# A graph network's kernel: comparison operands and reciprocals of a norm moved between SBUF and PSUM

## The chip, the cores and the metric

The kernel runs on one core of a Trainium2 chip. The metric is the device time of one execution in microseconds (us). The engines that appear below are TensorE (PE), VectorE (DVE), ScalarE (ACT), GpSimd (POOL) and SyncE (SP). The queue of POOL issues the gathers, that of SP nearly all other transfers.

## What is computed

Two layers of a graph network over 12,500 nodes and 212,500 edges, in float32, each followed by a layer norm:

```
x_transformed = einsum('ni,rio->rno', x, weight)          # first layer: 8 relations
x = layernorm(x + segment_sum(x_transformed[type, col], row) + bias)

se = concatenate([x[row], edge_attr])                     # second layer, per edge
h = relu(group_norm(se @ W1a + b1a))                      # 256 columns, 8 groups
h = relu(group_norm(h @ W1b + b1b))                       # 128 columns, 8 groups
agg = segment_mean(h, col)
g = relu(group_norm(concatenate([x, agg]) @ W2a + b2a))   # per node
x = layernorm(x + g @ W2b + b2b)
```

A group norm here is (h - mean) * rsqrt(var + eps) in each of 8 groups of columns, and then a weight and a bias. The means are folded into the weights beforehand, so on the edges only squares, their sums, roots and reciprocals are left.

## The kernel before

The edges, padded to 1664 tiles of 128, are worked through in 416 quads of four tiles (`Q` = 416, `QT` = 4). There are four phases: tables (some 320 us), the first loop over the quads (`phase_edges0`), the second loop over them (`phase_edges1`), and the nodes (`phase_nodes2`). Each engine runs its own instruction stream, a software pipeline written out by hand (`pipeline`): in step s it does the stages of the quads s, s-1, s-2 and so on, each at its lag, and semaphores join the engines. Buffers have 2 (`RING`) or 4 (`DEEP`) slots.

**First loop.** For each quad POOL issues four indirect DMAs (L738), each of which gathers 128 rows of `y_table` into `vals`; it waits for the row numbers `y_idx`, which ACT copies (L869), and for a free one of four slots. DVE makes `picks` (L770), 4 x 256 columns of zeros and ones: a row of numbers, `k.iota`, is compared with each edge's place `k.src_rel`. PE multiplies `vals` by `picks` into `ps_span` (L830), and DVE adds that to the nodes' sums in `acc` (L785). For the second loop DVE also makes `hot` (L774 from `k.iota` and `k.rel`, L776 from `k.apart` and `k.step`), which is stored; PE multiplies the edge attributes (L609), ACT copies the products out of PSUM (L616), and SP stores them. Finished nodes are normed in between, one tile in four quads.

**Second loop.** For each quad POOL gathers four times 128 rows of `xa_table` (L1027). The order on DVE in one step is: sums of squares of the second norm, `ss_b` (L1158), and of the first, `ss_a` (L1164); the sum of gathered rows and edge products, `a` (L1171); one reciprocal (L1178) over both norms' roots, 64 columns of `sd`, which ACT has written (L1104 and L1117), into `rs`; then `norm_b` (L1184), the product of `psB` and its half of `rs`; then `norm_a` (L1190), the product of `a` and the other half. PE transposes `norm_a` (L1042) one step later, multiplies by the second weights (L1067, L1068), transposes `norm_b` and back (L1050, L1058) and sums by window (L1082, L1085). The step of ACT is: squares of `a`; the root `sd_b`; the first half of the relu `hT` (L1111); the root `sd_a`; the second half; and then the rest.

Each of these DVE instructions reads two inputs or one, and where they lie before the change is this: L770, L774, L776, L1171 and L1190 read both from SBUF; L785 and L1184 read one from PSUM and one from SBUF; L1158 and L1164 read one, from SBUF; L1178 reads `sd` from PSUM.

Of the kernel before, what the change touches and what calls it, by code (L numbers as in the profile page):

```python
# [536 lines left out]
def phase_edges0(nc, k):  # L537
# [5 lines left out]
    with ExitStack() as ctx:  # L543
# [219 lines left out]

        def vector_steps(dve, windowed):
            if windowed:
                for slot, at in spans(dve, SCALE):
                    if (q := at(0)) is not None:
                        if had(q, DEEP):
                            dve.wait_ge(spans_ready, q - (DEEP - 1))
                        nc.vector.tensor_tensor(picks[:, slot], k.iota[:].unsqueeze(1).broadcast_to((P, QT, SPAN)),  # L770
                                                spread(k.src_rel[:, bass.ds(q * QT, QT)], P, SPAN), ALU.is_equal).then_inc(picks_ready, 1)
                        if had(q, DEEP):
                            dve.wait_ge(hot_stored[slot], uses(q - DEEP, slot, 16, DEEP))
                        nc.vector.tensor_tensor(hot[:, slot, 0:QT * WIDTH].rearrange("p (j n) -> p j n", j=QT), k.iota[:, 0:WIDTH].unsqueeze(1).broadcast_to((P, QT, WIDTH)),  # L774
                                                spread(k.rel[:, bass.ds(q * QT, QT)], P, WIDTH), ALU.is_equal).then_inc(hot_ready, 1)
                        nc.vector.tensor_tensor(hot[:, slot, QT * WIDTH:HOT].unsqueeze(1), k.apart[:].unsqueeze(1), spread(k.step[:, bass.ds(q, 1)], P, WIDTH),  # L776
                                                ALU.is_equal).then_inc(hot_ready, 1)
                    if (q := at(SUM)) is not None:
                        firsts = [dve.value_load(k.src_first[0:1, bass.ds(q * PAIRS + j, 1)], min_val=0, max_val=NODES) for j in range(PAIRS)]
                        dve.wait_ge(spans_ready, q + 1)  # L780
                        for j in range(PAIRS):
                            if had(q, 1) or j > 0:
                                dve.wait_ge(added_up, q * PAIRS + j)
                            span = k.acc[:, bass.ds(firsts[j], SPAN)]
                            nc.vector.tensor_tensor(span, ps_span[:, at_slot(slot, SUM), j * SPAN:(j + 1) * SPAN], span, ALU.add).then_inc(added_up, 1)  # L785
                    if (i := tile_at(slot, at, VAR)) is not None:
                        sum_squares(dve, i)
                    if (i := tile_at(slot, at, SCALE)) is not None:
                        scale_node(dve, i)
                return  # L790
            for slot, at in quads(dve, KEYS):
                if (q := at(GATHER)) is not None:
                    s = at_slot(slot, GATHER)
                    if had(q, RING):
                        dve.wait_ge(gathered[s], uses(q - RING, s, 16 * QT))

                    nc.vector.scalar_tensor_tensor(out=y_idx[:, s, :], in0=k.dst_f[:, bass.ds(q * QT, QT)], scalar=float(R),
                                                   in1=k.type_i[:, bass.ds(q * QT, QT)], op0=ALU.mult, op1=ALU.add).then_inc(y_ready, 1)
                if (q := at(KEYS)) is not None:
                    s = at_slot(slot, KEYS)  # L800
                    dve.wait_ge(keys_in[s], uses(q, s, 16))
                    if had(q, RING):
                        dve.wait_ge(sum_ready, q - 1)
                    compare_keys(nc, keys[:, s, :], k.src_f, q, eq[:, s], eq_ready)
                    dve.wait_ge(eq_ready, q + 1)
                    if had(q, RING):
                        dve.wait_ge(added, (q - 1) * (16 * QT))
                    first_of_key(nc, dve, q, k.lower[:], eq[:, s], before[:], k.src_f, k.src_trash, dup[:], mixed[:],
                                 idx[:, s, :], found)
            for slot, at in pipeline(dve, Y_TILES, 0):  # L810
                t = at(0)
                dve.wait_ge(rows_turned, t + 1)
                nodes = k.acc[:, bass.ds(t * P, P)]
# [116 lines left out]
def phase_edges1(nc, k):  # L930
# [3 lines left out]
    with ExitStack() as ctx:  # L934
# [12 lines left out]
        hbT = sb("e1_hbT", [P, RING, QE], FP32)  # L947
        h = sb("e1_h", [P, RING, QT, SW], FP32)
        ss_a, ss_b = (sb(f"e1_{n}", [P, RING, QT * G], FP32) for n in ("ss_a", "ss_b"))
        rs = sb("e1_rs", [P, RING, 2, QT * G], FP32)  # L950
        hot = sb("e1_hot", [P, DEEP, HOT], FP32)
        window_sums = sb("e1_window_sums", [P, RING, SW], FP32)
        keys = sb("e1_keys", [P, RING, QE], I32)
# [5 lines left out]
        merged = sb("e1_merged", [P, RING, QT, SW], FP32)  # L959
        psT, psB, psM = pb("e1_psT", [P, 2, QT, P]), pb("e1_psB", [P, RING, QT, C]), pb("e1_psM", [P, QT * C])  # L960
        psN, psH = pb("e1_psN", [P, QT, P]), pb("e1_psH", [P, QT, C])
        sd = pb("e1_sd", [P, RING, 2, BANK // (2 * RING)])[:, :, :, 0:QT * G]
        S = {n: sem(f"e1_{n}_ready") for n in ("a", "sq_a", "ss_a", "sd_a", "rs", "norm_a", "t", "hT", "b", "sq_b", "ss_b", "sd_b", "norm_b",
                  "n", "hbT", "turned_back", "h", "eq", "found", "counted", "sum", "out", "ones")}
        idx_in = [sem(f"e1_idx_in{i}") for i in range(DEEP)]
        edge_a_in = [sem(f"e1_edge_a_in{i}") for i in range(DEEP)]
# [125 lines left out]
        def scalar_steps(act, windowed):  # L1092
            flat = lambda x: x.rearrange("p j c -> p (j c)")
            for slot, at in steps(act, MERGE):
# [5 lines left out]
                    nc.scalar.activation(sq_a[:, s, :], a[:, at_slot(slot, SQ_A, DEEP), :], ACT.Square).then_inc(S["sq_a"], 1)  # L1100
                if (q := at(GN_B)) is not None:
                    act.wait_ge(S["ss_b"], q + 1)
                    act.wait_ge(S["rs"], q + (GN_B - GN_A - 1))
                    nc.scalar.activation(sd[:, slot % RING, 1, :], ss_b[:, at_slot(slot, GN_B), :], ACT.Sqrt, bias=k.eps[:], scale=float(G) / C).then_inc(S["sd_b"], 1)  # L1104
                for half in range(2):
                    if (q := at(TURN)) is not None:
# [40 lines left out]
        def vector_steps(dve, windowed):  # L1147
# [3 lines left out]
            for slot, at in steps(dve, MERGE):  # L1151
# [13 lines left out]
                if (q := at(ADD)) is not None:  # L1165
# [3 lines left out]
                    if had(q, DEEP):  # L1169
                        dve.wait_ge(S["sq_a"], q - (DEEP - 1))  # L1170
                    nc.vector.tensor_tensor(a[:, s, :], edge_a[:, s, :], xa[:, s].rearrange("p j h -> p (j h)"), ALU.add).then_inc(S["a"], 1)  # L1171
                if of_a is not None or of_b is not None:
                    if of_a is not None:
                        dve.wait_ge(S["sd_a"], of_a + 1)
                    if of_b is not None:
                        dve.wait_ge(S["sd_b"], of_b + 1)
                    of = slice(0 if of_a is not None else 1, 2 if of_b is not None else 1)
                    nc.vector.reciprocal(rs[:, slot % RING, of, :], sd[:, slot % RING, of, :]).then_inc(S["rs"], 1)  # L1178
                    dve.wait_ge(S["rs"], of_a + 1 if of_a is not None else of_b + (GN_B - GN_A + 1))
                if (q := of_b) is not None:  # L1180
                    s = at_slot(slot, GN_B)
                    if had(q, RING):
                        dve.wait_ge(S["n"], q - 1)
                    nc.vector.tensor_tensor(groups(norm_b[:, s, :], QT * G), psB[:, s].rearrange("p j (g k) -> p (j g) k", g=G),  # L1184
                                            spread(rs[:, slot % RING, 1, :], P, C // G), ALU.mult).then_inc(S["norm_b"], 1)
                if (q := of_a) is not None:
                    s = at_slot(slot, GN_A)
                    if had(q, RING):
                        dve.wait_ge(S["t"], (q - 1) * 2)
                    nc.vector.tensor_tensor(groups(norm_a[:, s, :], QT * G), groups(a[:, at_slot(slot, GN_A, DEEP), :], QT * G),  # L1190
                                            spread(rs[:, slot % RING, 0, :], P, H // G), ALU.mult).then_inc(S["norm_a"], 1)
                if (q := at(EQ)) is not None and not windowed:
                    s = at_slot(slot, EQ)
                    if had(q, RING):
# [312 lines left out]
```

## Time and profile before

| | us |
|---|---|
| median of 3 executions | 5186.16 (5183.62 to 5208.49) |
| the profiled execution | 5186.69 |
| its span in the trace | 5184.9 |
| first loop: first to last gather issued | 340.69 to 2637.5 |
| second loop: first to last gather issued | 2682.88 to 4950.4 |

Of the span PE is busy for 86%, DVE for 72%, POOL for 71% and ACT for 53%. These shares are averages over loops with different limits, so each loop is read by itself: the busy time of each engine in a window, what its instructions waited for, and the length of single instructions. The profile counts an indirect DMA on POOL as busy from its start until its descriptors have been made, and not until the data has landed.

### The profile page before, as it was taken

The numbers are of one execution on the slowest core, as the hardware profiler recorded it, in microseconds if no ns is written. First come the engines' busy times: TensorE is split into PE (matmuls) and PEld (weight loads), VectorE is DVE, ScalarE is ACT, GpSimd is POOL, SyncE is SP. The second block draws the span as 40 slices with busy tenths as digits, with TensorE's granted clock in tenths as the row PEclk, the third lists the DMA queues.
The fourth block names the chain that finished last, engine by engine and source line by source line (L and its number), as shares of the span: only waits on it lengthen the run. The fifth ranks groups of instructions, "written<-read, shape, count | busy, mean of one in ns | idle before, by whom it ended". The sixth has DMA issues, their size and how long they took to land. (4 is left out here: it accounts for less than half of the span.)

```text
span 5184.9 us, 106510 instructions
## 1 busy us (share of the span) xinstructions
PE 4463.2 (86%) x26637; PEld 3620.0 (70%) x26637; DVE 3737.2 (72%) x5575; ACT 2766.9 (53%) x5406; POOL 3700.8 (71%) x3523
## 2 busy tenths in 40 slices
PE   6767777778877777877759999999999999999987
PEld 3345656556655566656638888888888888888866
DVE  8854444444444444444539999999999999999969
ACT  3322222222222222222228888888888888888855
POOL 4637777777777777777757777777777777777710
PEclk8889999999999999999979999999999999999999
DMA  5466777767777777777757777777777777777744
GB/s 215 163 224 221 222 230 232 237 222 239 239 230 231 238 229 243 235 232 231 244 180 218 230 231 230 228 227 230 230 230 228 228 230 230 230 229 227 230 149 157
DMA packets 597886, 1157.35 MB, mean 223 GB/s; under 512 B 162417, under 2 KB 335218, under 8 KB 597042
## 3 DMA queue, kind: packets, MB, share of 16 engines
q1 hardware_dynamic: 462114, 821.76, 48.0%
q0 software_dynamic: 134688, 328.18, 22.0%
q10 hardware_dynamic: 1008, 6.54, 0.3%
q8 instruction: 32, 0.52, 0.0%
q14 instruction: 44, 0.36, 0.0%
HBM read 759.57 MB, written 396.45 MB: 223 GB/s over the span
## 5 line engine op out<-in xcount | busy, mean ns | idle before, releaser
L738 POOL DMA_INDIRECT e_vals<-y_table,e_y_idx x1664 | 1789.9, 1076 | 521.4 <-issue 482.8
L1027 POOL DMA_INDIRECT e_xa<-xa_table,e_xa_idx x1664 | 1760.7, 1058 | 552.2 <-issue 494.4
L616 ACT COPY e_edge_a<-e_ps_a 128x1024 f32<-128x1024 f32 x416 | 421.0, 1012 | 1730.4 <-PE e_ps_a L609 1730.4
L830 PE MATMUL e_ps_span<-e_picks,e_vals 128*128 128x256 f32 x3328 | 899.1, 418 | 509.6 <-DMA e_vals<-y_table,e_y_idx 486.0
L830 PEld LDWEIGHTS e_ps_span<-e_picks,e_vals 128*128 128x128 f32 x3328 | 654.0, 204 | 718.1 <-issue 497.7
L785 DVE TENSOR_TENSOR acc<-e_ps_span,acc 128x256 f32 x832 | 353.6, 425 | 1070.1 <-PE e_ps_span L830 942.6
L609 PE MATMUL e_ps_a<-w1a_e,e_ea 128*128 128x256 f32 x3328 | 817.2, 390 | 15.5 <-DMA e_ea<-in_ea_T 15.5
L609 PEld LDWEIGHTS e_ps_a<-w1a_e,e_ea 128*128 128x128 f32 x3328 | 646.2, 199 | 147.8 <-issue 45.4
L1067 PE MATMUL e_psB<-w1b_c,e_hT 128*128 128x128 f32 x3328 | 688.1, 289 | 0.0
L1068 PE MATMUL e_psB<-w1b_c,e_hT 128*128 128x128 f32 x3328 | 645.4, 276 | 0.0
L1111 ACT ACTIVATE e_hT<-e_psT,gn1a 128x512 f32<-128x512 f32 x832 | 635.1, 763 | 3.6 <-PE e_psT L1042 3.3
L1067 PEld LDWEIGHTS e_psB<-w1b_c,e_hT 128*128 128x128 f32 x3328 | 504.7, 192 | 94.6 <-issue 94.6
L770 DVE TENSOR_TENSOR e_picks<-iota,src_rel 128x1024 f32<-128x1024 f32 x416 | 507.5, 1220 | 24.5 <-issue 24.4
L1171 DVE TENSOR_TENSOR e_a<-e_edge_a,e_xa 128x1024 f32<-128x1024 f32 x416 | 505.0, 1214 | 25.7 <-DMA e_xa<-xa_table,e_xa_idx 20.8
L1190 DVE TENSOR_TENSOR e_norm_a<-e_a,e_rs 128x1024 f32<-128x1024 f32 x416 | 518.1, 1245 | 0.1
L1068 PEld LDWEIGHTS e_psB<-w1b_c,e_hT 128*128 128x128 f32 x3328 | 507.1, 193 | 0.0
L1164 DVE TENSOR_REDUCE e_ss_a<-e_sq_a 128x32 f32<-128x1024 f32 x416 | 502.2, 1207 | 0.0
L1042 PE MATMUL e_psT<-eye,e_norm_a 128*128 128x128 f32 x3328 | 456.8, 281 | 42.8 <-DVE e_norm_a L1190 42.8
L1100 ACT ACTIVATE e_sq_a<-e_a 128x1024 f32<-128x1024 f32 x416 | 440.4, 1059 | 51.0 <-DVE e_a L1171 25.6
L1082 PE MATMUL e_psM<-e_h,e_hot 128*64 128x129 f32 x3328 | 457.9, 279 | 0.4 <-issue 0.4
L1042 PEld LDWEIGHTS e_psT<-eye,e_norm_a 128*128 128x128 f32 x3328 | 358.9, 141 | 116.7 <-issue 73.8
L1082 PEld LDWEIGHTS e_psM<-e_h,e_hot 128*64 128x64 f32 x3328 | 356.5, 136 | 50.5 <-issue 1.1
(208 smaller groups left out, 5787.6 us busy)
## 6 DMA issues: line engine op xcount, KB each, us to landing
edge_a<-e_edge_a SPq DMA_DIRECT2D x416, 512.0 KB
e_edge_a<-edge_a SPq DMA_DIRECT2D x416, 512.0 KB
e_ea<-in_ea_T SPq DMA_DIRECT2D x416, 256.0 KB, 3.0
hot<-e_hot SPq DMA_DIRECT2D x416, 160.0 KB
e_hot<-hot SPq DMA_DIRECT2D x416, 160.0 KB
y_table<-t_y SPq DMA_DIRECT2D x98, 512.0 KB, 2.8
e_vals<-y_table,e_y_idx POOLq DMA_INDIRECT x1664
e_xa<-xa_table,e_xa_idx POOLq DMA_INDIRECT x1664
```

What stands on the lines that cost most here:

```text
L609: last = nc.tensor.matmul(ps_a[:, j * H:(j + 1) * H], ea[:, slot, j * P:(j + 1) * P], k.w1a_e[:], start=True, stop=True)
L738: nc.gpsimd.indirect_dma_start(vals[:, slot, j, :], None, k.y.rearrange("n (r c) -> (n r) c", r=R), bass.IndirectOffsetOnAxis(ap=y_idx[:, ...
L770: nc.vector.tensor_tensor(picks[:, slot], k.iota[:].unsqueeze(1).broadcast_to((P, QT, SPAN)), spread(k.src_rel[:, bass.ds(q * QT, QT)], P, ...
L830: last = nc.tensor.matmul(ps_span[:, slot % RING, half * SPAN:(half + 1) * SPAN], vals[:, slot, j, :], picks[:, slot, j, :], start=j % PAI ...
L1027: nc.gpsimd.indirect_dma_start(xa[:, s, j, :], None, k.xa, bass.IndirectOffsetOnAxis(ap=xa_idx[:, s, j:j + 1], axis=0)).then_inc(gathered[ ...
L1042: last = nc.tensor.transpose(psT[:, half, j, :], norm_a[:, s, j * H + half * P:j * H + (half + 1) * P], k.eye[:])
L1067: nc.tensor.matmul(psB[:, s, j, :], hT[:, s, 0, j, :], k.w1b_c[:, 0, :], start=False, stop=False)
L1068: last = nc.tensor.matmul(psB[:, s, j, :], hT[:, s, 1, j, :], k.w1b_c[:, 1, :], start=False, stop=j == QT - 1)
L1082: last = nc.tensor.matmul(psM[0:WIDTH, 0:SW], hot[:, of, j * WIDTH:(j + 1) * WIDTH], h[:, s, j, :], start=j == 0, stop=j == QT - 1 and not ...
L1111: nc.scalar.activation(flat(hT[:, s, half]), flat(psT[:, half]), ACT.Relu, bias=k.gn1a[:, 1, half:half + 1], scale=k.gn1a[:, 0, half:half ...
L1171: nc.vector.tensor_tensor(a[:, s, :], edge_a[:, s, :], xa[:, s].rearrange("p j h -> p (j h)"), ALU.add).then_inc(S["a"], 1)
L1190: nc.vector.tensor_tensor(groups(norm_a[:, s, :], QT * G), groups(a[:, at_slot(slot, GN_A, DEEP), :], QT * G), spread(rs[:, slot % RING, 0 ...
```

## The change

In the first loop a new PSUM tile `ps_iota` takes a copy of `k.iota` (256 columns) and of `k.apart` (64 columns), made once before the loop. The three comparisons read it in place of the SBUF rows. Their other input and their output stay in SBUF.

In the second loop `sd` moves from PSUM to SBUF, and `rs` is split into two: `rs_b` in SBUF and `rs_a` in PSUM, in the bank that `sd` had. The one reciprocal of 64 columns becomes two of 32, each with a semaphore of its own, that of the second norm first. `norm_a` then reads `a` from SBUF and `rs_a` from PSUM, and `norm_b` reads `psB` from PSUM and `rs_b` from SBUF. The root `sd_b` on ACT waits only for the reciprocal of two quads earlier.

```diff
+        ps_iota = ctx.enter_context(nc.psum_tensor("e0_ps_iota", [P, BANK], FP32))
...
             if windowed:
+                nc.vector.tensor_copy(ps_iota[:, 0:SPAN], k.iota[:]).then_inc(iota_ready, 1)
+                nc.vector.tensor_copy(ps_iota[:, SPAN:SPAN + WIDTH], k.apart[:]).then_inc(iota_ready, 1)
+                dve.wait_ge(iota_ready, 2)
...
-                        nc.vector.tensor_tensor(picks[:, slot], k.iota[:].unsqueeze(1).broadcast_to((P, QT, SPAN)),
+                        nc.vector.tensor_tensor(picks[:, slot], ps_iota[:, 0:SPAN].unsqueeze(1).broadcast_to((P, QT, SPAN)),
...
-        rs = sb("e1_rs", [P, RING, 2, QT * G], FP32)
+        sd = sb("e1_sd", [P, RING, 2, QT * G], FP32)
+        rs_b = sb("e1_rs_b", [P, RING, QT * G], FP32)
...
-        sd = pb("e1_sd", [P, RING, 2, BANK // (2 * RING)])[:, :, :, 0:QT * G]
+        rs_a = pb("e1_rs_a", [P, RING, BANK // RING])[:, :, 0:QT * G]
...
-                    act.wait_ge(S["rs"], q + (GN_B - GN_A - 1))
+                    if had(q, RING):
+                        act.wait_ge(S["rs_b"], q - 1)
...
-                    of = slice(0 if of_a is not None else 1, 2 if of_b is not None else 1)
-                    nc.vector.reciprocal(rs[:, slot % RING, of, :], sd[:, slot % RING, of, :]).then_inc(S["rs"], 1)
-                    dve.wait_ge(S["rs"], of_a + 1 if of_a is not None else of_b + (GN_B - GN_A + 1))
...
+                    dve.wait_ge(S["sd_b"], q + 1)
+                    nc.vector.reciprocal(rs_b[:, s, :], sd[:, slot % RING, 1, :]).then_inc(S["rs_b"], 1)
...
+                    dve.wait_ge(S["sd_a"], q + 1)
+                    nc.vector.reciprocal(rs_a[:, s, :], sd[:, slot % RING, 0, :]).then_inc(S["rs"], 1)
...
-                                            spread(rs[:, slot % RING, 0, :], P, H // G), ALU.mult).then_inc(S["norm_a"], 1)
+                                            spread(rs_a[:, s, :], P, H // G), ALU.mult).then_inc(S["norm_a"], 1)
```

On DVE at the entry of the first loop stood, before, the comparisons of the first quads, one after another:

```order
L531 COMPARE_AND_BRANCH
L770 TENSOR_TENSOR e_picks<-iota,src_rel 128x1024
L774 TENSOR_TENSOR e_hot<-iota,rel 128x256
L776 TENSOR_TENSOR e_hot<-apart,step 128x64
L770 TENSOR_TENSOR e_picks<-iota,src_rel 128x1024
```

In the changed kernel, at the same place on DVE:

```order
L531 COMPARE_AND_BRANCH
L768 COPY e_ps_iota<-iota 128x256
L769 COPY e_ps_iota<-apart 128x64
L775 TENSOR_TENSOR e_picks<-e_ps_iota,src_rel 128x1024 [waits e0_iota]
L779 TENSOR_TENSOR e_hot<-e_ps_iota,rel 128x256
L781 TENSOR_TENSOR e_hot<-e_ps_iota,step 128x64
```

Two copies came in ahead of the first comparison, once for the whole loop, and the comparisons read `e_ps_iota`.

On DVE in the second loop, one whole step of the pipeline stood before like this (in brackets the semaphores that the instruction waits for):

```order
L1158 TENSOR_REDUCE e_ss_b<-e_sq_b 128x32 [waits e1_sd_b_ready,e1_sq_b_ready]
L1164 TENSOR_REDUCE e_ss_a<-e_sq_a 128x32 [waits e1_sd_a_ready,e1_sq_a_ready]
L1171 TENSOR_TENSOR e_a<-e_edge_a,e_xa 128x1024 [waits e1_sq_a_ready,e1_gathered3,e1_edge_a_in3]
L1178 RECIPROCAL e_rs<-e_sd 128x64 [waits e1_sd_b_ready,e1_sd_a_ready]
L1184 TENSOR_TENSOR e_norm_b<-e_psB,e_rs 128x512 [waits e1_n_ready,e1_rs_ready]
L1190 TENSOR_TENSOR e_norm_a<-e_a,e_rs 128x1024 [waits e1_t_ready]
```

In the changed kernel the same step on DVE is:

```order
L1165 TENSOR_REDUCE e_ss_b<-e_sq_b 128x32 [waits e1_sd_b_ready,e1_sq_b_ready]
L1171 TENSOR_REDUCE e_ss_a<-e_sq_a 128x32 [waits e1_sd_a_ready,e1_sq_a_ready]
L1178 TENSOR_TENSOR e_a<-e_edge_a,e_xa 128x1024 [waits e1_sq_a_ready,e1_gathered3,e1_edge_a_in3]
L1182 RECIPROCAL e_rs_b<-e_sd 128x32 [waits e1_sd_b_ready]
L1186 RECIPROCAL e_rs_a<-e_sd 128x32 [waits e1_sd_a_ready]
L1192 TENSOR_TENSOR e_norm_b<-e_psB,e_rs_b 128x512 [waits e1_n_ready,e1_rs_b_ready]
L1199 TENSOR_TENSOR e_norm_a<-e_a,e_rs_a 128x1024 [waits e1_t_ready,e1_rs_ready]
```

The reciprocal of the second norm no longer waits for the root of the first, and one instruction more stands in the step; nothing else changed its place.

## Rows read from the trace of the kernel before

**Rows 1.** Windows: from:to, length, then busy time by engine, PE's clock, DMA share.
```profile
1000.00:2000.00 1000.00, 784.30 (x3160) 602.65 (x3161) 481.66 (x1038) 254.42 (x588) 779.71 (x723) 0.95 0.72 234
...
4000.00:5000.00 1000.00, 988.39 (x7802) 863.67 (x7802) 944.03 (x1076) 848.19 (x1625) 737.70 (x699) 1.00 0.73 220
```

**Rows 2.** Waits, 1000 to 2000 us: total us, times, longest us.
```profile
POOL e_vals L738 <- issue: 209.7, 688, 0.3
PE e_ps_span L830 <- DMA e_vals<-y_table,e_y_idx: 206.1, 113, 4.1
...
POOL e_vals L738 <- PE e_ps_span L830: 5.5, 18, 0.3
POOL e_vals L738 <- ACT e_y_idx L869: 5.2, 17, 0.3
```

**Rows 3.** Groups by form, first loop (340 to 2640 us): busy us, mean ns, idle before.
```profile
L738 POOL DMA_INDIRECT e_vals<-y_table,e_y_idx x1664 | 1789.9, 1076 | 521.4 <-issue 482.8 <-ACT e_y_idx L869 26.3 <-PE e_ps_span L830 12.2
...
L785 DVE TENSOR_TENSOR acc<-e_ps_span,acc 128x256 f32 x830 | 352.8, 425 | 1064.5 <-PE e_ps_span L830 937.1 <-issue 69.6 <-DVE acc L785 0.5
L774 DVE TENSOR_TENSOR e_hot<-iota,rel 128x256 f32<-128x256 f32 x413 | 174.7, 423 | 112.8 <-DMA hot<-e_hot 111.7
```

**Rows 4.** Timeline of the first loop, 1500 to 1518 us: start, length, instruction.
```profile
1504.43 0.95 POOL L738 DMA_INDIRECT e_vals<-y_table,e_y_idx  x1 [0.30 <-issue]
...
1504.54 0.99 DVE L785 TENSOR_TENSOR acc<-e_ps_span,acc 128x256 f32 x2 [5.67 <-PE e_ps_span L830]
1505.44 1.21 DVE L770 TENSOR_TENSOR e_picks<-iota,src_rel 128x1024 f32<-128x1024 f32 x1
1505.69 1.79 POOL L738 DMA_INDIRECT e_vals<-y_table,e_y_idx  x1 [0.30 <-issue]
```

**Rows 5.** Timeline of POOL at the first loop's end, past the last comparison.
```profile
2630.30 0.95 POOL L738 DMA_INDIRECT e_vals<-y_table,e_y_idx  x1 [0.31 <-issue]
...
2636.57 0.95 POOL L738 DMA_INDIRECT e_vals<-y_table,e_y_idx  x1 [0.30 <-issue]
```

**Rows 6.** Timeline of the second loop, 4000 to 4012 us, POOL and DVE.
```profile
4000.61 0.69 DVE L1158 TENSOR_REDUCE e_ss_b<-e_sq_b 128x32 f32<-128x512 f32 x1
...
4001.21 1.21 DVE L1164 TENSOR_REDUCE e_ss_a<-e_sq_a 128x32 f32<-128x1024 f32 x1
...
4001.89 0.95 POOL L1027 DMA_INDIRECT e_xa<-xa_table,e_xa_idx  x1 [0.30 <-issue]
...
4002.34 1.22 DVE L1171 TENSOR_TENSOR e_a<-e_edge_a,e_xa 128x1024 f32<-128x1024 f32 x1
...
4003.14 1.24 POOL L1027 DMA_INDIRECT e_xa<-xa_table,e_xa_idx  x1 [0.30 <-issue]
...
4003.61 0.56 DVE L1178 RECIPROCAL e_rs<-e_sd 128x64 f32<-128x64 f32 x1
...
4004.20 0.69 DVE L1184 TENSOR_TENSOR e_norm_b<-e_psB,e_rs 128x512 f32<-128x512 f32 x1
...
4009.42 0.56 DVE L1178 RECIPROCAL e_rs<-e_sd 128x64 f32<-128x64 f32 x1 [0.33 <-ACT e_sd L1117]
```

**Rows 7.** Timeline of the second loop, PE alone, once a quad.
```profile
3999.87 1.10 PE L1082 MATMUL e_psM<-e_h,e_hot 128*64 128x129 f32 x8
...
4005.32 1.10 PE L1082 MATMUL e_psM<-e_h,e_hot 128*64 128x129 f32 x8
```

**Rows 8.** Waits of PE, 2700 to 4900 us.
```profile
PE e_psT L1042 <- DVE e_norm_a L1190: 42.8, 11, 30.2
```

**Rows 9.** Groups by form, second loop (2683 to 4951 us).
```profile
L1190 DVE TENSOR_TENSOR e_norm_a<-e_a,e_rs 128x1024 f32<-128x1024 f32 x412 | 513.2, 1246 | 0.1
...
L1117 ACT ACTIVATE e_sd<-e_ss_a,eps 128x32 f32<-128x32 f32 x413 | 114.8, 278 | 0.6
...
L1178 DVE RECIPROCAL e_rs<-e_sd 128x32 f32<-128x32 f32 x3 | 1.1, 350 | 0.0
```

**Rows 10.** Groups by form among the nodes (5000 to 5185 us).
```profile
L1333 ACT ACTIVATE n_sd<-n_ss,eps 128x32 f32<-128x32 f32 x14 | 4.5, 321 | 9.8 <-DVE n_ss L1376 9.8
```

More of the change, by code:

```diff
@@ L581, in phase_edges0 @@
         hot_ready, hot_stored = sem("e0_hot_ready"), [sem(f"e0_hot_stored{i}") for i in range(DEEP)]
+        iota_ready = sem("e0_iota")
         node_ready, centred, squared, var_ready, sd_ready, reciprocal = (
@@ L773, in vector_steps @@
                             dve.wait_ge(hot_stored[slot], uses(q - DEEP, slot, 16, DEEP))
-                        nc.vector.tensor_tensor(hot[:, slot, 0:QT * WIDTH].rearrange("p (j n) -> p j n", j=QT), k.iota[:, 0:WIDTH].unsqueeze(1).broadcast_to((P, QT, WIDTH)),
+                        nc.vector.tensor_tensor(hot[:, slot, 0:QT * WIDTH].rearrange("p (j n) -> p j n", j=QT), ps_iota[:, 0:WIDTH].unsqueeze(1).broadcast_to((P, QT, WIDTH)),
                                                 spread(k.rel[:, bass.ds(q * QT, QT)], P, WIDTH), ALU.is_equal).then_inc(hot_ready, 1)
-                        nc.vector.tensor_tensor(hot[:, slot, QT * WIDTH:HOT].unsqueeze(1), k.apart[:].unsqueeze(1), spread(k.step[:, bass.ds(q, 1)], P, WIDTH),
+                        nc.vector.tensor_tensor(hot[:, slot, QT * WIDTH:HOT].unsqueeze(1), ps_iota[:, SPAN:SPAN + WIDTH].unsqueeze(1), spread(k.step[:, bass.ds(q, 1)], P, WIDTH),
                                                 ALU.is_equal).then_inc(hot_ready, 1)
@@ L961, in phase_edges1 @@
         psN, psH = pb("e1_psN", [P, QT, P]), pb("e1_psH", [P, QT, C])
-        sd = pb("e1_sd", [P, RING, 2, BANK // (2 * RING)])[:, :, :, 0:QT * G]
-        S = {n: sem(f"e1_{n}_ready") for n in ("a", "sq_a", "ss_a", "sd_a", "rs", "norm_a", "t", "hT", "b", "sq_b", "ss_b", "sd_b", "norm_b",
+        rs_a = pb("e1_rs_a", [P, RING, BANK // RING])[:, :, 0:QT * G]
+        S = {n: sem(f"e1_{n}_ready") for n in ("a", "sq_a", "ss_a", "sd_a", "rs", "rs_b", "norm_a", "t", "hT", "b", "sq_b", "ss_b", "sd_b", "norm_b",
                   "n", "hbT", "turned_back", "h", "eq", "found", "counted", "sum", "out", "ones")}
@@ L1171, in vector_steps @@
                     nc.vector.tensor_tensor(a[:, s, :], edge_a[:, s, :], xa[:, s].rearrange("p j h -> p (j h)"), ALU.add).then_inc(S["a"], 1)
[L1172 to L1176, printed above, removed]
-                    of = slice(0 if of_a is not None else 1, 2 if of_b is not None else 1)
-                    nc.vector.reciprocal(rs[:, slot % RING, of, :], sd[:, slot % RING, of, :]).then_inc(S["rs"], 1)
-                    dve.wait_ge(S["rs"], of_a + 1 if of_a is not None else of_b + (GN_B - GN_A + 1))
                 if (q := of_b) is not None:
                     s = at_slot(slot, GN_B)
+                    dve.wait_ge(S["sd_b"], q + 1)
+                    nc.vector.reciprocal(rs_b[:, s, :], sd[:, slot % RING, 1, :]).then_inc(S["rs_b"], 1)
+                if (q := of_a) is not None:
+                    s = at_slot(slot, GN_A)
+                    dve.wait_ge(S["sd_a"], q + 1)
+                    nc.vector.reciprocal(rs_a[:, s, :], sd[:, slot % RING, 0, :]).then_inc(S["rs"], 1)
+                if (q := of_b) is not None:
+                    s = at_slot(slot, GN_B)
+                    dve.wait_ge(S["rs_b"], q + 1)
                     if had(q, RING):
@@ L1184, in vector_steps @@
                     nc.vector.tensor_tensor(groups(norm_b[:, s, :], QT * G), psB[:, s].rearrange("p j (g k) -> p (j g) k", g=G),
-                                            spread(rs[:, slot % RING, 1, :], P, C // G), ALU.mult).then_inc(S["norm_b"], 1)
+                                            spread(rs_b[:, s, :], P, C // G), ALU.mult).then_inc(S["norm_b"], 1)
                 if (q := of_a) is not None:
                     s = at_slot(slot, GN_A)
+                    dve.wait_ge(S["rs"], q + 1)
                     if had(q, RING):
```

## Prediction, on record before the result

> **What bounds the kernel now.** I read the windows first, loop by loop, then the waits, then the timeline. In a window of 1000 us of the first loop POOL issues 723 gathers [rows 1], which is 180.75 quads, so a quad takes 5.53 us. POOL is busy for 779.7 us of it, and the waits give 209.7 us more as "issue", 0.3 us before each gather [rows 2]: together 99% of the window. What it waits for beyond that, a slot from PE or a number from ACT, is put down with 5.5 and 5.2 us, never over 0.3 at a time, which is the same fixed gap under another name. So POOL's stream of gathers sets the pace of the first loop. The others have room: PE is busy for 784.3 / 180.75 = 4.34 us a quad, DVE for 2.66, ACT for 1.41, and the DMA engines' share of 0.72 is 3.98 us. PE waits 206.1 us for gathers to land [rows 2]: it waits behind POOL.
>
> Now the gathers themselves. One takes 0.95 us in most rows, and 1076 ns in the mean [rows 3]. The timeline shows which ones are longer [rows 4]. That at 1505.69 took 1.79 us: DVE had started `picks` at 1505.44 and ended it at 1506.65, and the gather ended at 1507.48, 0.83 us later.  So it looks as if the gather stood still until the running `picks` was done, and then did the rest of its work. That at 1504.43 ran beside `acc` (L785), an addition of the same kind but with one of its inputs in PSUM, and took the plain 0.95. Past the last comparison, gathers come every 1.25 us: from 2630.30 to 2636.57 five intervals in 6.27 us, all of 0.95 with 0.30 between [rows 5]. In the second loop it is the same: the gather at 4003.14, in the middle of `a` (L1171, both inputs in SBUF, ended at 4003.56), took 1.24 and ended 0.82 us after it [rows 6]. What holds a gather up is a DVE instruction with both inputs in SBUF.
>
> The second loop is another case. PE is busy for 988 of 1000 us at full clock [rows 1]; the same group of matmuls starts at 3999.87 and 4005.32, 5.45 us apart [rows 7]; and all of PE's waits in 2200 us come to 42.8, of which one of 30.2 is the filling of the pipeline [rows 8]. PE sets the pace. POOL follows it, although it never seems to wait either: whatever it is ahead, it loses by standing behind `a`. DVE with 944 of 1000 us is second.
>
> **The change, part by part.** First loop: all three comparisons get one input from PSUM and become instructions of the kind of `acc`. If that frees the gathers, 1664 of them take 0.95 us: 1789.9 - 1664 x 0.95 = 1789.9 - 1580.8 = 209.1 us less on the engine that sets the pace, or 5.02 us a quad in place of 5.53. What is late next: PE needs 4.34, so it keeps 0.7 us of room a quad; the DMA engines go from a share of 0.72 to 0.72 x 5.53 / 5.02 = 0.79; DVE and ACT are far off. PE's longest wait for a gather is 4.1 us [rows 2], and POOL may be four quads, 20 us, ahead of PE, so single late transfers are caught. I take the full 209 and, for the range, 30 us less for waits that show up when three of four engines have less room.
>
> Whether the comparisons cost more from PSUM: 256 columns took 425 ns with one input in PSUM and 423 with both in SBUF [rows 3]. So nothing; and were it 0.1 us each, DVE's 2.66 us a quad of 5.02 would hide it. The two copies and their wait before the loop: copies of 256 and 64 columns by the price of the comparisons of that width, 0.42 + 0.22, once, while PE waits for its first gather: 0 to 0.6 us.
>
> Second loop: PE's work isn't touched, so nothing is gained by freeing POOL from `norm_a`. The question is whether DVE stays under 5.45 us a quad. It is busy for 944.0 / 183.5 = 5.14 (window over 5.45). The one reciprocal runs 0.56 us, and `norm_b` starts 0.59 after it started [rows 6], since it waits for the result. Two of 32 columns take 350 ns each (the only such form in this loop [rows 9]): 0.70 us if nothing overlaps, 0.54 if each overlaps the next by 0.08 as neighbours on DVE do (`ss_b` starts at 4000.61, runs 0.69, and `ss_a` starts at 4001.21). That is -0.05 to +0.11 us. I take +0.05. Where DVE waited 0.33 us for the root `sd_a` (4009.42), the first of the two now fills the wait. `norm_a` takes 1246 ns in the mean against 1.22 for `a`; its excess is the same collision seen from the other side, and should go: -0.03. DVE comes to 5.1 to 5.25, under 5.45. Writing `sd` into SBUF costs ACT 321 in place of 278 ns [rows 9, 10], twice a quad, +0.09 on 848 / 183.5 = 4.62: hidden too. ACT's looser wait costs nothing. The new wait of `norm_a` for `rs_a` was already one for `rs`. So 0 for this loop.
>
> What no row shows is a read from PSUM in which one value is repeated 32 times, as `norm_a` will read `rs_a`. The nearest rows are `norm_b`, whose input from PSUM is read straight at 0.69 us for 512 columns, no dearer than `ss_b` (0.69), and the same repetition from SBUF. Its bounds: 0, and, if each value were fetched anew at half speed, another 1.07 us on `norm_a`. I take 0, by the nearest row.
>
> The Trainium skill's page "SBUF — State Buffer", section "Who interferes with whom", says that a VectorE instruction with two SBUF inputs contends with a GpSimd instruction that reads SBUF, but infers that descriptor generation needs the write side of the shared port and so isn't held by a `tensor_tensor`. By the first half the gain is the one above; by the second `picks` would hold nothing, and the change would give 5187 us. This trace sides with the first half: 1.79 us beside `picks`, and 1.24 beside `a`.
>
> The page "Perfetto Trace Analysis", section "Optimizing Scalar/DVE Operations", has a DVE instruction's access overhead at about 60 ns on SBUF and 125 on PSUM. An estimate by it would put 65 ns on `norm_a` and bring DVE to about 5.3 us a quad, still under PE. The trace, with 425 against 423 ns, doesn't show the difference.
>
> The sum: the profiled execution took 5186.7. Less 209.1, plus 0.5 for the copies, is 4978.1. That execution lies 0.5 above the median; with a little for new waits I predict **4979**.
>
> **The rivals.**
> *The full gain is cut short by the next limit.* At a DMA share of 0.79 gathers could land late, or PE, which also works on a tile of nodes in every fourth quad, could miss its slots, and POOL would wait for a slot. For it: PE's waits for gathers reach 4.1 us. Against: with four slots POOL's wait for one never shows. If a quad came to 5.25 us: 416 x (5.53 - 5.25) = 116 us gained, 5070.
> *The change doesn't do what it should.* The hold depends on something other than the inputs, such as the write of 1024 columns into SBUF, which stays. Against it: `ss_a`, which reads 1024 columns, ran beside the gather of 4001.89 without holding it [rows 6], and so did `acc`, which writes 256 into SBUF; and `a` and `picks`, which hold, differ from `acc` in length as well, so this isn't closed. Then 5187.
> *Slower: `norm_a` pays for its repeated read from PSUM.* At half speed DVE would need 5.2 + 1.07 = 6.3 us a quad against PE's 5.45, and the second loop would take 416 x 0.85 = 354 us more: 4979 + 354 = 5333. It decides from 0.25 us on (DVE's room), and cancels the whole gain at 0.25 + 209 / 416 = 0.75 us a quad. For it: no row excludes it. Against it: all DVE rows here run at one element a cycle wherever they read.
>
> **How the numbers follow.** The forecast, 4979 and within 4965 to 4995, has 0.80. A gain cut short, 4995 to 5150, has 0.10. No effect, around 5187, has 0.04. Slower, above 5212, has 0.04, and a small extra in DVE that eats most of the gain 0.02. The low end, 4965, is the full sum less 14 us for the spread of the runs, as nothing can gain more than the 209. The high end is 5020, which takes in the 30 us for new waits and some of the second case; then 0.85 lies within. A measurement here tells about 0.5%, 26 us, from no change. Faster by more than that: 0.80 + 0.10 + 0.01 = 0.91; within it 0.05; slower 0.04.
>
> **What would show it.** Right, if in the first loop every gather takes 0.95 us, POOL's group falls from 1790 to about 1581 us of busy time, and quads come every 5.02 us; if in the second loop the same group of PE's matmuls still comes every 5.45 us, gathers beside `norm_a` aren't lengthened and those beside `a` still are; if the two reciprocals take about 0.35 us each and `norm_a` 1.22. Wrong, if gathers next to `picks` are still longer than 1 us, if POOL's waits for a slot or for `y_idx` grow past 0.3 us, or if PE starts to wait for `norm_a` in the second loop.

## The result, and the profile after

| | before | after |
|---|---|---|
| median, us | 5186.93 (5183.62 to 5208.49, 4 runs) | 4976.11 (4974.30 to 4976.96, 4 runs) |
| span of the profiled execution, us | 5184.9 | 4974.2 |
| ratio | | 0.9585, 95% interval 0.9559 to 0.9611 |

The change saves 210 us, 4.1%. The prediction was 4979, within 4965 to 5020.

The windows of the changed kernel, one in each loop, with the columns of [rows 1]:

```profile
1000.00:2000.00 1000.00, 832.62 (x3488) 635.18 (x3488) 530.69 (x1145) 279.50 (x646) 757.35 (x797) 0.99 0.79 258
3500.00:4500.00 1000.00, 1000.00 (x7899) 874.50 (x7898) 947.43 (x1287) 863.98 (x1653) 776.32 (x735) 1.00 0.74 229
```

In the first loop 797 gathers are issued in 1000 us against 723 [rows 1], so a quad takes 4000 / 797 = 5.02 us in place of 5.53. In the second loop it is 735, 5.44 us a quad, and PE is busy throughout. The kernel before has the same in that window:

```profile
3500.00:4500.00 1000.00, 1000.00 (x7896) 874.28 (x7896) 969.77 (x1103) 864.56 (x1654) 776.27 (x735) 1.00 0.76 229
```

The window of 4000 to 5000 us in [rows 1] has 699 gathers only, because the second loop's gathers end at 4950.4. Its busy times are therefore too low for a quad of this loop: DVE was busy for 969.8 us of 1000 before, and is busy for 947.4 now.

The groups by form of the first loop (340 to 2430 us), against [rows 3]:

```profile
L740 POOL DMA_INDIRECT e_vals<-y_table,e_y_idx x1663 | 1581.7, 951 | 521.0 <-issue 459.9 <-ACT e_y_idx L874 45.9 <-PE e_ps_span L835 15.2
...
L775 DVE TENSOR_TENSOR e_picks<-e_ps_iota,src_rel 128x1024 f32<-128x1024 f32 x413 | 502.7, 1217 | 16.9 <-issue 16.9
...
L779 DVE TENSOR_TENSOR e_hot<-e_ps_iota,rel 128x256 f32<-128x256 f32 x413 | 173.4, 420 | 87.4 <-DMA hot<-e_hot 85.2
```

A gather now takes 951 ns in the mean, where it took 1076: the whole group lost 1789.9 - 1582.6 = 207 us (1582.6 is the figure for all 1664 on the page of the profile). The gaps before the gathers, 521 us, are the same to 0.4 us. The comparisons take 1217 and 420 ns with their row in PSUM, against 1220 and 423 before; nothing is paid for that.

Two stretches of the changed kernel's timeline, one in each loop:

```profile
1504.49 1.23 DVE L775 TENSOR_TENSOR e_picks<-e_ps_iota,src_rel 128x1024 f32<-128x1024 f32 x1 [0.19 <-issue]
...
1505.50 0.95 POOL L740 DMA_INDIRECT e_vals<-y_table,e_y_idx  x1 [0.30 <-issue]
```

```profile
3499.40 1.63 POOL L1033 DMA_INDIRECT e_xa<-xa_table,e_xa_idx  x1 [0.30 <-issue]
...
3501.18 1.21 DVE L1199 TENSOR_TENSOR e_norm_a<-e_a,e_rs_a 128x1024 f32<-128x1024 f32 x1
...
3501.33 0.95 POOL L1033 DMA_INDIRECT e_xa<-xa_table,e_xa_idx  x1 [0.30 <-issue]
...
3504.08 1.22 DVE L1178 TENSOR_TENSOR e_a<-e_edge_a,e_xa 128x1024 f32<-128x1024 f32 x1
...
3505.11 1.02 POOL L1033 DMA_INDIRECT e_xa<-xa_table,e_xa_idx  x1 [0.30 <-issue]
3505.22 0.35 DVE L1182 RECIPROCAL e_rs_b<-e_sd 128x32 f32<-128x32 f32 x1
3505.48 0.30 DVE L1186 RECIPROCAL e_rs_a<-e_sd 128x32 f32<-128x32 f32 x1
3505.69 0.68 DVE L1192 TENSOR_TENSOR e_norm_b<-e_psB,e_rs_b 128x512 f32<-128x512 f32 x1
```

The gather at 1505.50 starts in the middle of `picks` and takes the plain 0.95 us. In the second loop the gather at 3501.33 runs through `norm_a` unhindered. `a`, which still reads twice from SBUF, holds one gather a quad: that of 3505.11 meets its end and takes 1.02 (`a` ends at 3505.30, the gather at 3506.13, 0.83 us later, the distance that [rows 4, 6] have), and that of 3499.40 takes 1.63.

Groups by form of the second loop, first the gathers before (2683 to 4951 us), which [rows 9] leave out:

```profile
L1027 POOL DMA_INDIRECT e_xa<-xa_table,e_xa_idx x1664 | 1760.7, 1058 | 552.2 <-issue 494.4 <-DMA e_xa_idx<-in_src_quads 57.8
```

and after (2473 to 4741 us), against [rows 9]:

```profile
L1033 POOL DMA_INDIRECT e_xa<-xa_table,e_xa_idx x1664 | 1757.6, 1056 | 551.3 <-issue 494.6 <-DMA e_xa_idx<-in_src_quads 56.7
...
L1199 DVE TENSOR_TENSOR e_norm_a<-e_a,e_rs_a 128x1024 f32<-128x1024 f32 x412 | 497.7, 1208 | 0.1
...
L1182 DVE RECIPROCAL e_rs_b<-e_sd 128x32 f32<-128x32 f32 x409 | 141.8, 347 | 0.0
L1186 DVE RECIPROCAL e_rs_a<-e_sd 128x32 f32<-128x32 f32 x412 | 131.0, 318 | 9.7
L1124 ACT ACTIVATE e_sd<-e_ss_a,eps 128x32 f32<-128x32 f32 x412 | 128.4, 312 | 0.5
```

`norm_a` came down from 1246 to 1208 ns, and yet the gathers take 1056 ns in the mean, where they took 1058: what no longer holds them at `norm_a` holds them longer at `a`, since PE sets the pace and POOL has the time. In the timelines from 3500 to 3900 us the gathers lost 0.36 us a quad at `a` and 0.06 at `norm_a` before, and lose 0.42 at `a` and nothing at `norm_a` now.

### The profile page after: what moved, and what is told of

Same layout as the page of the kernel before. It is cut to its first block and busy times, and to the rows that moved or that the text cites. A ratio compares the mean times of both kernels' runs of the same rounds, so it can differ in the third digit from the quotient of the medians.

```text
span 4974.2 us, 106423 instructions
## 1 busy us (share of the span) xinstructions
PE 4388.2 (88%) x26637; PEld 3551.7 (71%) x26637; DVE 3684.7 (74%) x5990; ACT 2766.8 (56%) x5406; POOL 3489.6 (70%) x3523
## 5 line engine op out<-in xcount | busy, mean ns | idle before, releaser
L1033 POOL DMA_INDIRECT e_xa<-xa_table,e_xa_idx x1664 | 1757.6, 1056 | 551.3 <-issue 494.6
L740 POOL DMA_INDIRECT e_vals<-y_table,e_y_idx x1664 | 1582.6, 951 | 521.3 <-issue 460.2
L835 PE MATMUL e_ps_span<-e_picks,e_vals 128*128 128x256 f32 x3328 | 846.6, 399 | 376.2 <-DMA e_vals<-y_table,e_y_idx 333.4
L835 PEld LDWEIGHTS e_ps_span<-e_picks,e_vals 128*128 128x128 f32 x3328 | 614.6, 194 | 594.5 <-issue 382.5
L611 PE MATMUL e_ps_a<-w1a_e,e_ea 128*128 128x256 f32 x3328 | 795.1, 383 | 15.5 <-DMA e_ea<-in_ea_T 15.5
L611 PEld LDWEIGHTS e_ps_a<-w1a_e,e_ea 128*128 128x128 f32 x3328 | 626.9, 193 | 139.1 <-issue 43.4
L1178 DVE TENSOR_TENSOR e_a<-e_edge_a,e_xa 128x1024 f32<-128x1024 f32 x416 | 506.1, 1217 | 24.4 <-DMA e_xa<-xa_table,e_xa_idx 18.8
L775 DVE TENSOR_TENSOR e_picks<-e_ps_iota,src_rel 128x1024 f32<-128x1024 f32 x416 | 506.3, 1217 | 17.0 <-issue 16.9
L1199 DVE TENSOR_TENSOR e_norm_a<-e_a,e_rs_a 128x1024 f32<-128x1024 f32 x416 | 502.6, 1208 | 0.1
L1106 ACT ACTIVATE e_sq_a<-e_a 128x1024 f32<-128x1024 f32 x416 | 440.3, 1058 | 50.1 <-issue 25.4
```

What stands on the lines that cost most here:

```text
L611: last = nc.tensor.matmul(ps_a[:, j * H:(j + 1) * H], ea[:, slot, j * P:(j + 1) * P], k.w1a_e[:], start=True, stop=True)
L740: nc.gpsimd.indirect_dma_start(vals[:, slot, j, :], None, k.y.rearrange("n (r c) -> (n r) c", r=R), bass.IndirectOffsetOnAxis(ap=y_idx[:, ...
L775: nc.vector.tensor_tensor(picks[:, slot], ps_iota[:, 0:SPAN].unsqueeze(1).broadcast_to((P, QT, SPAN)), spread(k.src_rel[:, bass.ds(q * QT, ...
L835: last = nc.tensor.matmul(ps_span[:, slot % RING, half * SPAN:(half + 1) * SPAN], vals[:, slot, j, :], picks[:, slot, j, :], start=j % PAI ...
L1033: nc.gpsimd.indirect_dma_start(xa[:, s, j, :], None, k.xa, bass.IndirectOffsetOnAxis(ap=xa_idx[:, s, j:j + 1], axis=0)).then_inc(gathered[ ...
```

## The experiments

All times are medians of three to five rounds beside the kernel before; its own medians on those chips were 5183 to 5194 us.

### Each part of the change alone

The first loop's part alone: `phase_edges1` as before. A line of the edit, against the changed kernel:

```diff
...
-        rs_a = pb("e1_rs_a", [P, RING, BANK // RING])[:, :, 0:QT * G]
+        sd = pb("e1_sd", [P, RING, 2, BANK // (2 * RING)])[:, :, :, 0:QT * G]
...
```

> Only the first loop's part of the change (comparisons against rows in PSUM); the second loop as before. My theory: the whole gain comes from gathers that a two-SBUF-input comparison no longer holds, so 4976 to 4981 us, the changed kernel's time within 5 us, gathers of the first loop at 0.95 us. Rival: the second loop's part gave some of the gain, for example through norm_a; then this would be 20 us or more above 4976.

Measured: 4982.24 us (4977.41 to 4997.01), ratio 0.9594 (0.9578 to 0.9610). The interval overlaps that of the whole change; the median is 1 us past what my theory allowed. The second loop's part alone, with the comparisons back on SBUF rows:

```diff
...
-        ps_iota = ctx.enter_context(nc.psum_tensor("e0_ps_iota", [P, BANK], FP32))
...
```

> Only the second loop's part (split reciprocals, rs_a in PSUM). My theory: PE sets the pace there at 5.45 us a quad, so 5183 to 5187 us, no change that can be told, though norm_a falls from 1246 to about 1208 ns. Rival: the second loop's part is worth something by itself; then under 5165.

Measured: 5189.07 us (5176.72 to 5199.08), 2 us above the range that I had given, on a chip on which the kernel before took 5192.29; ratio 0.9994 (0.9984 to 1.0003). That is nothing, although `norm_a` fell to 1207 ns there too. So the gain is the first loop's. What was left open were 6 us between the first part alone and both, which I repeated on one chip:

> The changed kernel once more, on the same chip as the kernel with the first loop's part alone, to see whether the second loop's part is worth the 6 us that the medians of two chips differ by. Expected: 4973 to 4980 us, spread under 8 us, and a second loop that reaches its steady 5.447 us a quad within 40 quads.

> The first loop's part alone, once more. If holds by norm_a make the start of the second loop slower, as the profile of its first run has it (5.68 and 5.50 us a quad over the first 80 quads): 3 to 12 us above the changed kernel, with a spread of 10 us or more. Rival (chance of the chip): within 2 us of it.

Measured: 4979.81 us (4975.37 to 4982.89) for both parts, 4979.43 (4974.20 to 4980.69) for the first alone. My theory that the second loop regularly starts more slowly without its part fell: the difference isn't there. The second part is worth nothing that these runs can tell.

### What exactly holds a gather

Only `picks` in PSUM, the two short comparisons back on SBUF:

```diff
-... ps_iota[:, 0:WIDTH].unsqueeze(1).broadcast_to((P, QT, WIDTH)),
+... k.iota[:, 0:WIDTH].unsqueeze(1).broadcast_to((P, QT, WIDTH)),
-... ps_iota[:, SPAN:SPAN + WIDTH].unsqueeze(1), spread(k.step[:, bass.ds(q, 1)], P, WIDTH),
+... k.apart[:].unsqueeze(1), spread(k.step[:, bass.ds(q, 1)], P, WIDTH),
```

> The changed kernel, but only picks (1024 columns) reads its row from PSUM; the two comparisons for hot (256 and 64 columns, 0.42 and 0.22 us, one right after the other) read both inputs from SBUF again. My theory: a gather waits for the rest of the two-input instruction that it meets. A stretch of about 0.56 us that a gather meets at a random point of its 1.255 us spacing costs 0.56 x 0.56 / (2 x 1.255) = 0.12 us a quad, 50 us in all, so 5010 to 5030. Rival (the hold comes from the 1024 columns written or from long instructions alone): 4976 as in the changed kernel.

Measured: 4987.04 us (4983.63 to 4988.62), below the 5010 to 5030 expected. The short comparisons do hold gathers, but for some 5 to 10 us, not 50. The group by form of its gathers:

```profile
L740 POOL DMA_INDIRECT e_vals<-y_table,e_y_idx x1664 | 1592.7, 957 | 521.4 <-issue 456.0 <-ACT e_y_idx L874 52.3 <-PE e_ps_span L835 13.1
```

That is 1592.7, against 1582.6 to 1587.3 in the nine traces in which every comparison of this loop reads its row from PSUM. The kernel with the first loop's part alone, on the same chip, took 4982.24 us. My estimate took the two as one stretch of 0.56 us that a gather meets at random. The timeline of the kernel before shows what was wrong with that. From 400 to 2600 us, 293 gathers had started before a `picks` and were still running when it started, and all took 0.95 or 0.96 us. Of those that started after it, 325 did so between 0.06 and 1.08 us after its start, and every one ended 0.81 to 0.84 us after its end. So a gather is held only if it starts while such an instruction runs and more than some 0.13 us before its end (0.95 - 0.82). An estimate by this rule, instruction by instruction, is ((0.42 - 0.13)^2 + (0.22 - 0.13)^2) / (2 x 1.255) = 0.037 us a quad, 15 us in all. For `picks` it gives (1.22 - 0.13)^2 / (2 x 1.255) = 0.47 us a quad, 197 us of the 207.

Then one more DVE instruction a quad in the first loop, its result unread, in three forms: two inputs in SBUF; one of them in PSUM; a plain copy.

```diff
...
+nc.vector.tensor_tensor(junk[:], k.iota[:].unsqueeze(1).broadcast_to((P, QT, SPAN)),
+                        spread(k.src_rel[:, bass.ds(q * QT, QT)], P, SPAN), ALU.is_equal).then_inc(junked, 1)
```

> The changed kernel with one more comparison of 1024 columns a quad in the first loop, whose result nobody reads, with both inputs in SBUF. DVE has the room for its 1.2 us (2.7 of 5.02 us a quad used). My theory: it brings back the hold of picks, 0.4 to 0.6 us a quad, 5140 to 5220 us, and single gathers of up to 2 us. Rival (the gain came from something else, such as less traffic on SBUF): under 5000.

```diff
...
+nc.vector.tensor_tensor(junk[:], ps_iota[:, 0:SPAN].unsqueeze(1).broadcast_to((P, QT, SPAN)),
+                        spread(k.src_rel[:, bass.ds(q * QT, QT)], P, SPAN), ALU.is_equal).then_inc(junked, 1)
```

> As the run with an extra comparison with two SBUF inputs, but the extra comparison reads its row from PSUM; same length, same 1024 columns written into SBUF. My theory (the second SBUF input is what holds a gather): 4974 to 4985 us, all gathers at 0.95 us. Rival (writes of 1024 columns, or more work on DVE, hold gathers): 5050 or more.

```diff
...
+nc.vector.tensor_copy(junk[:].rearrange("p j n -> p (j n)"), k.zeros[:, 0:QT * SPAN]).then_inc(junked, 1)
```

> The changed kernel with an extra float32 copy of 1024 columns from SBUF to SBUF a quad in the first loop: one input. If only a second tensor input holds a gather: 4976. Rival: a copy that runs at two elements a cycle (then about 0.6 us long) takes the second port as well and holds gathers too; at 0.6 us it costs about 0.6 x 0.6 / (2 x 1.255) = 0.14 us a quad, 60 us, so about 5035. I lean to the rival if the copy takes about 0.6 us, and to 4976 if it takes 1.2.

Measured: 5144.73 us (5141.67 to 5149.75), 4971.48 us (4969.70 to 4975.80; 4974 to 4985 was expected) and 5045.95 us (5042.20 to 5050.75). The groups by form of the gathers and of the extra instruction, first with two inputs in SBUF:

```profile
L742 POOL DMA_INDIRECT e_vals<-y_table,e_y_idx x1664 | 1751.7, 1053 | 521.4 <-issue 469.7 <-ACT e_y_idx L880 37.0 <-PE e_ps_span L841 14.6
...
L787 DVE TENSOR_TENSOR e_junk<-iota,src_rel 128x1024 f32<-128x1024 f32 x414 | 503.3, 1216 | 0.0
```

with one in PSUM:

```profile
L742 POOL DMA_INDIRECT e_vals<-y_table,e_y_idx x1663 | 1582.1, 951 | 507.0 <-issue 454.5 <-ACT e_y_idx L880 33.6 <-PE e_ps_span L841 18.9
...
L787 DVE TENSOR_TENSOR e_junk<-e_ps_iota,src_rel 128x1024 f32<-128x1024 f32 x413 | 501.1, 1213 | 0.0
```

and with the copy:

```profile
L742 POOL DMA_INDIRECT e_vals<-y_table,e_y_idx x1664 | 1653.0, 993 | 521.6 <-issue 467.7 <-ACT e_y_idx L879 40.7 <-PE e_ps_span L840 13.1
...
L787 DVE COPY e_junk<-zeros 128x1024 f32<-128x1024 f32 x413 | 295.0, 714 | 0.0
```

The first two instructions do the same work, write the same 1024 columns and take the same 1.21 us. The one brings 1751.7 - 1582.6 = 169 us of hold back and 169 us of time (5144.7 - 4976.1); the other brings nothing. So it is the second tensor input in SBUF, neither the write nor the load on DVE, by which a comparison holds gathers: the rival of the prediction by which the change does nothing is closed. The copy has one tensor input and holds all the same, 70 us of hold and 70 us of time. It takes 0.68 us for its 1024 columns when nothing holds it and 0.71 in the mean, where the comparisons take 1.21. The timeline of that kernel shows that it meets gathers in three ways, one pair of rows for each:

```profile
1500.58 0.68 DVE L787 COPY e_junk<-zeros 128x1024 f32<-128x1024 f32 x1
1500.72 1.36 POOL L742 DMA_INDIRECT e_vals<-y_table,e_y_idx  x1 [0.31 <-issue]
...
1504.90 0.95 POOL L742 DMA_INDIRECT e_vals<-y_table,e_y_idx  x1 [0.31 <-issue]
1505.49 0.88 DVE L787 COPY e_junk<-zeros 128x1024 f32<-128x1024 f32 x1
...
1530.90 1.18 POOL L742 DMA_INDIRECT e_vals<-y_table,e_y_idx  x1 [0.30 <-issue]
1531.27 0.68 DVE L787 COPY e_junk<-zeros 128x1024 f32<-128x1024 f32 x1
```

In the first the gather starts during the copy. The copy ends at 1501.26, the gather at 1502.08, 0.82 us later, the same distance as behind `picks`. In the second the gather is 0.59 us old when the copy starts, and now the copy is lengthened, to 0.88. In the third the gather is 0.37 us old and is held nevertheless, to 1532.08, 0.13 us after the copy's end. Between 400 and 2400 us every gather that was 0.20 to 0.50 us old when the copy started ended 0.11 to 0.13 us after it. No comparison held a gather that had started before it. So a copy holds a gather at two points, and an instruction with two inputs in SBUF at the first of them alone. The Trainium skill's page "VectorE: DVE Perf Modes", section "Mode 2×_2P — use both read ports for one tensor", says that a float32 copy within SBUF splits its one input over both read ports to go at twice the rate; the 0.68 us against 1.21 and the hold agree with it.

### What sets the pace of the second loop

I left out four of PE's matmuls a quad, in the changed kernel and in the one with the first part alone, which changes the result:

```diff
...
-nc.tensor.matmul(psB[:, s, j, :], hT[:, s, 0, j, :], k.w1b_c[:, 0, :], start=False, stop=False)
-last = nc.tensor.matmul(psB[:, s, j, :], hT[:, s, 1, j, :], k.w1b_c[:, 1, :], start=False, stop=j == QT - 1)
+last = nc.tensor.matmul(psB[:, s, j, :], hT[:, s, 0, j, :], k.w1b_c[:, 0, :], start=False, stop=j == QT - 1)
```

> The changed kernel without the second half of the product with W1b on the edges (L1074, four matmuls a quad, 0.89 us of PE): what it leaves out changes the result. PE then needs 4.56 us a quad in the second loop. My theory: DVE sets the pace at its own 5.09 us, and the gathers fall in behind it, so 416 x (5.447 - 5.10) = 145 us less: 4825 to 4845. Rival: POOL sets it, at 5.02 plus a random hold by a of 0.4 to 0.6 us, and the time stays at 4970 or above.

> The same omission in the kernel that has only the first loop's part, so the second loop has one reciprocal and rs in SBUF. My theory: DVE at 5.24 us a quad or POOL, held by both a and norm_a, sets the pace; 50 to 120 us slower than the same omission in the changed kernel, 4885 to 4950. That would be what the second loop's part is worth once PE is not the limit. Rival: no difference between the two, so the second loop's part is worth nothing even then.

Measured: 4813.88 us (4810.13 to 4824.34) with both parts, 11 us under the range expected, since a quad came to 5.04 us and not to 5.10. With the first part alone it is 4924.14 us (4896.28 to 4997.08). The profiled execution of the second was its longest, 4997.08; the other three lie between 4896.28 and 4934.34, with a median of 4913.94. Its rows show what happened in that execution, and the size is read from the other three. The windows, waits and gathers of the two, first with both parts:

```profile
3500.00:4500.00 1000.00, 915.16 (x6939) 766.45 (x6940) 1000.00 (x1389) 919.03 (x1785) 758.28 (x794) 1.00 0.83 248
```

```profile
L1033 POOL DMA_INDIRECT e_xa<-xa_table,e_xa_idx x1664 | 1611.1, 968 | 552.3 <-issue 473.9 <-DMA e_xa_idx<-in_src_quads 78.3
```

then with the first alone:

```profile
3500.00:4500.00 1000.00, 836.58 (x6342) 700.61 (x6343) 954.90 (x1089) 868.99 (x1631) 778.70 (x727) 1.00 0.75 227
```

```profile
DVE e_a L1175 <- issue: 20.8, 46, 1.0
DVE e_a L1175 <- DMA e_xa<-xa_table,e_xa_idx: 16.0, 40, 0.8
```

```profile
L1032 POOL DMA_INDIRECT e_xa<-xa_table,e_xa_idx x1664 | 1787.5, 1074 | 549.2 <-issue 467.0 <-DMA e_xa_idx<-in_src_quads 82.3
```

With both parts DVE is busy for all of the 1000 us, gathers are held little (968 ns in the mean), and a quad takes 4000 / 794 = 5.04 us. POOL has next to no room there either: four gathers at their plain spacing of 1.255 us take 5.02. In the profiled execution with the first part alone gathers take 1074 ns, DVE waits for them, and a quad takes 5.50. The other three executions come to 5.04 + 100 / 416 = 5.28 us a quad by their median (an estimate); that the same waits make up their 0.24 us isn't shown. So the second loop's part would be worth about 100 us (4913.94 - 4813.88) if PE weren't the limit; as PE is, it is worth nothing.

Last, one more DVE product a quad in the second loop, of 128 and of 512 columns, that reads one repeated value from PSUM:

```diff
...
+nc.vector.tensor_tensor(junk[:], rs_a[:, 0, 0:1].broadcast_to((P, 128)), k.zeros[:, 0:128], ALU.mult)
```

> The changed kernel with one more DVE product a quad in the second loop, 128 columns, about 0.2 us between starts, whose result nobody reads; one input is a value in PSUM repeated 128 times. DVE's steps add up to 5.09 us a quad, PE's to 5.447, so there is room for 0.35: my theory says 4974 to 4980, no change. Rival (the chain from PE over ACT and DVE back to PE has no room): 20 us or more above.

> The same with 512 columns, about 0.6 us between starts. My theory: DVE comes to 5.68 us a quad and sets the pace, 416 x (5.68 - 5.447) = 97 us more: 5060 to 5090. It also prices a read from PSUM of one repeated value: 0.69 us long if it is like other reads, 1.2 if each is fetched anew. Rival (DVE isn't second in line): under 5000.

Measured: 4976.82 us (4973.59 to 4977.44), and 5052.86 us (5048.90 to 5055.35). The smaller one is free. The larger one costs 77 us, where 97 was expected, and lies 7 us under the range given: its window shows DVE at the full 1000 us and 710 gathers, 5.63 us a quad in place of 5.44.

```profile
3500.00:4500.00 1000.00, 976.77 (x7624) 843.72 (x7624) 1000.00 (x1419) 843.18 (x1596) 783.97 (x710) 1.00 0.77 221
```

```profile
L1203 DVE TENSOR_TENSOR e_junk<-e_rs_a,zeros 128x512 f32<-128x512 f32 x412 | 302.1, 733 | 0.0
```

512 columns of a repeated value from PSUM took 733 ns, where `norm_b` takes 723 in the same kernel: no doubling. From its start to that of the next instruction it is 0.60 us, so DVE's own work is 5.63 - 0.60 = 5.03 us a quad, which agrees with the 5.04 of the kernel with fewer matmuls.

## Why the prediction was right, point by point

- **The pace of the first loop.** Right. Nearly the whole gain is 1664 gathers going from 1076 to 951 ns: 207.3 us of the 209.1 in the sum. Both the cause and its size were in the trace of before, as the difference between a group's mean and its plain rows. At the time the cause rested on a few meetings, as the prediction says of its second rival; the runs with an extra comparison show it.
- **What is late next.** Right: nothing within 5.02 us a quad. The DMA share came to 0.79 as worked out. POOL's waits from 1000 to 2000 us grew from 5.5 to 8.2 us for a slot and from 5.2 to 13.4 for `y_idx`, but stayed at 0.3 us each at most, so the 30 us kept for them weren't needed.
- **The comparisons from PSUM.** Right: 420 against 423 ns, 1217 against 1220.
- **The second loop.** Right that it gives 0: a quad takes 5.44 us before and after, with PE busy throughout.
- **DVE's load in the second loop.** The figure came out, but by luck. 944.0 / 183.5 = 5.14 us a quad was read in a window that goes 50 us past the loop; from 3500 to 4500 us it was 969.8 / 183.75 = 5.28, so DVE stood closer to PE than the prediction had it. The change took 0.12 us off where +0.02 was forecast (+0.05 and -0.03), and both errors together give the 5.16 of after, within the forecast 5.1 to 5.25. The busy time isn't the whole answer either. What DVE needs when nothing else limits it is 5.04 us, so its room under PE is 5.45 - 5.04 = 0.41 us, more than the 0.2 to 0.35 given, and a dearer read on `norm_a` would have counted only from there. ACT was misread in the same window: 4.71 us a quad and not 4.62.
- **The reciprocals.** This term was mis-sized. I gave the pair -0.05 to +0.11 us and took +0.05. From the first reciprocal's start to that of `norm_b` it is 3505.69 - 3505.22 = 0.47 us against 0.59, so -0.12. The one that writes into PSUM takes 318 ns, the one into SBUF 347; I had priced both at 350. The error had no effect on the time, as DVE isn't the limit.
- **`norm_a`.** -38 ns, where -0.03 us was given. Before, where a gather started 0.03 us or less after `norm_a`, the gather took the plain 0.95 us and `norm_a` 1.26 to 1.29 in place of 1.22: the same collision from the other side, as the prediction says. The repeated read from PSUM, the one bound that could have turned the sign, costs nothing there.
- **`sd` in SBUF.** 312 in place of 278 ns, 321 expected; hidden.
- **The rival by which descriptors aren't held.** It didn't come about, and the runs with the extra comparison close it. The inference on the Trainium skill's page "SBUF — State Buffer", section "Who interferes with whom", that a `tensor_tensor` leaves descriptor generation alone, doesn't hold here: it cost 169 us. Only for a gather that has already started does this trace agree with it: the comparisons left those alone, and the copy didn't.
- **Beyond the sum.** The profiled span fell by 210.7 us, 3.4 more than the gathers' 207.3. 3.1 of them lie in the second loop, whose gathers start over 2263.5 us in place of 2266.6. That is within the spread of the runs, and no run shows a cause for it.

## What to carry to other kernels

Where POOL issues indirect DMAs back to back and sets the pace, compare their mean length with their shortest rows. If it is above, look at what DVE runs beside the long ones: two tensor inputs in SBUF, or a fast float32 copy within SBUF, are what hold them. An operand that never changes, copied once into a spare PSUM bank, freed them here at no cost that the rows show. Before doing the same in another loop, see who sets the pace there: two engines that never seem to wait can be one engine with the pace and another that loses its lead in the holds.

## What the runs showed of the hardware beyond that

- A gather has two points at which it can be held. At the first, some 0.13 us after its start, any of the three holds it, `picks`, `a` or a copy, and it ends 0.81 to 0.84 us after them. At the second only the copy holds it: a gather that was 0.20 to 0.50 us old when the copy started ended 0.11 to 0.13 us after it. A gather that was 0.53 to 0.77 us old ran its 0.95 us and lengthened the copy instead, from 0.68 to as much as 0.94.
- Which of the two gives way is a matter of who comes first. In the kernel before, a gather that started 0.01 or 0.02 us after `picks` was let through and made it wait (1.26 to 1.28 us in place of 1.22). One that started 0.05 us after it was held and took up to 2.00 us in all.
- The hold adapts. In the second loop gathers were held 1760.7 - 1582.6 = 178 us in all before (1582.6 is what as many unheld ones took in the changed first loop) and 175 us after, though one of their two holders was gone; with four matmuls fewer a quad it was 1611.1 - 1582.6 = 28 us. Here the hold shrank with the room on POOL, so the sum of the holds doesn't tell what freeing them is worth.
- PE's granted clock in the first loop (1000 to 2000 us) rose from 0.95 to 0.99 of its upper level as its busy time went from 784 to 833 of 1000 us. It isn't part of the gain, since PE didn't set the pace there.
